# A routed two-expert layer: new order of the front, ScalarE copies the indices, one gather for the first slot

## What was changed

The engines' lists ahead of the experts are put in a new order. ScalarE makes all eight `y` tiles and adds the row sums to the x_new tiles, which GpSimd did; GpSimd makes the derived constants, which VectorE did. The transposed `y` tiles get four homes instead of two. The row-sum matmuls move to the end of TensorE's front. The rows of slot 0 come by one indirect transfer of whole rows, are reordered by two copies on ScalarE into `res0`, and transposed by TensorE. ScalarE copies the gather and scatter indices of each slot, which GpSimd did. Chunks 0 and 1 of expert 1 are loaded right after the last `y` store. Of TensorE's front only the new order of its end is shown; the old one stands in the code above. In VectorE's list the six `normalise` calls and the two blocks of constants leave their old places, and all other calls stay, in a new order; its end is shown.

```diff
-        yT = [at(f"yT{q}", [P, KT, P], f32, YT + 4 * KB * q) for q in range(2)]
+        yT = [at(f"yT{q}", [P, KT, P], f32, (YT, YT + 4 * KB, WLO + 40 * KB, WLO + 44 * KB)[q]) for q in range(4)]
...
-        ACT_Y, DVE_Y = (1, 2), (0, 3, 4, 5, 6, 7)
+        YT_HOME = (0, 1, 2, 3, 0, 1, 0, 1)
+        YT_AFTER_GATE = {4: 0, 5: 1, 6: 4, 7: 5}
+        SCALE2 = (1, 1, 2, 2, 3, 4, 5, 6)
...
+            def load_w1(c):
+                sp.wait_ge(s_lo, c + 1)
+                sp.dma_start(stage[:, CK * c:CK * (c + 1), :], w_t[:, 1, CK * c:CK * (c + 1), :]).then_inc(s_w[c], 16)
...
-            load_w0(0)
-            load_w0(1)
-            store_y(0)
-            store_y(1)
-            load_w0(2)
-            load_w0(3)
-            store_x_new(0)
-            store_x_new(1)
-            store_y(2)
-            store_y(3)
-            store_x_new(2)
-            store_x_new(3)
+            for c in range(NCH):
+                load_w0(c)
+            for i in range(TPB):
+                store_y(i)
             for i in range(TPB, NT):
                 store_y(i)
-            for i in range(TPB, NT - 2):
+            load_w1(0)
+            load_w1(1)
+            for i in range(NT - 2):
                 store_x_new(i)
             sp.wait_ge(s_qt, NT)
             for e in range(2):
                 load_bias(e)
-            for q in range(2):
-                sp.wait_ge(s_g[q], 16 * NQ)
-            with sp.Fori(1, E) as n:
+            load_w1(2)
+            load_w1(3)
+            with sp.Fori(2, E) as n:
...
-            def add_rowsum(i):
-
-
-                wait_y(pool, i)
-                pool.wait_ge(s_rs, i // TPB + 1)
-                pool.tensor_scalar(xt[:, i, :], xt[:, i, :], 1.0, rsum[:, i:i + 1], ALU.mult, ALU.add).then_inc(s_oa, 1)
...
-            add_rowsum(0)
-            add_rowsum(1)
...
             centre_q1(6)
-            for i in range(2, NT):
-                add_rowsum(i)
             for i in (NT - 2, NT - 1):
                 pool.wait_ge(s_oa, i + 1)
                 pool.dma_start(out_t[i], xt[:, i, :]).then_inc(s_sc, 16)
 
-            def gather(slot, q, step):
-
-                col = entry(pool, COL, slot, (E + 1) * SPE - 1)
-                pool.tensor_copy(gidx[:, q, :], qidx[:, bass.ds(col, 1), :].rearrange("p c b -> p (c b)")).then_inc(s_pool, 1)
-                pool.wait_ge(s_pool, step)
-                settle(pool)
+            def gather(q):
...
                 pool.wait_ge(s_ys[q], 16 * NT // 2)
-            pool.wait_ge(s_qidx, 1)
-            for b in range(NQ):
-                pool.indirect_dma_start(out=y_rows[0][:, b * QD:(b + 1) * QD], out_offset=None, in_=y_quarters[:, :],
-                                        in_offset=bass.IndirectOffsetOnAxis(ap=qidx[:, 0, b:b + 1], axis=0)
-                                        ).then_inc(s_g[0], 16)
-            pool.wait_ge(s_col, 1)
-            gather(1, 1, 1)
-            pool.wait_ge(s_tp, 1)
-            gather(2, 0, 2)
+            pool.wait_ge(s_idx, 1)
+            pool.indirect_dma_start(out=y_rows[0][:, :], out_offset=None, in_=y_dram[:, :],
+                                    in_offset=bass.IndirectOffsetOnAxis(ap=idx[:, 0:1], axis=0)).then_inc(s_g[0], 16)
+            pool.wait_ge(s_gi, 1)
+            gather(1)
+            pool.wait_ge(s_gi, 2)
+            pool.wait_ge(s_perm, 2)
+            gather(0)
             pool.wait_ge(s_oi, 16 * (NT - 2))
             pool.wait_ge(s_sc, 32)
 
             def step(slot, q, turn):
-                pool.wait_ge(s_tp, slot + 2)
-                gather(slot + 3, 1 - q, slot * 2 + 3)
-                col = entry(pool, COL, slot, E * SPE - 1)
-                pool.tensor_copy(sidx[:, q:q + 1], idx[:, bass.ds(col, 1)]).then_inc(s_pool, 1)
-                pool.wait_ge(s_pool, slot * 2 + 4)
+                pool.wait_ge(s_gi, slot * 2 + 3)
+                settle(pool)
+                gather(1 - q)
+                pool.wait_ge(s_gi, slot * 2 + 4)
                 pool.wait_ge(s_sc, slot * 16 + 32)
...
                 act.wait_ge(s_yt, i + 1)
-                if i >= 2:
-                    act.wait_ge(s_gate, i - 1)
-                act.activation(yT[i % 2][:, :, :], ps_y[:, :, :], ACT.Copy).then_inc(s_ye, 1)
+                if i in YT_AFTER_GATE:
+                    act.wait_ge(s_gate, YT_AFTER_GATE[i] + 1)
+                act.activation(yT[YT_HOME[i]][:, :, :], ps_y[:, :, :], ACT.Copy).then_inc(s_ye, 1)
+
+            def add_rowsum(i):
+
+                act.wait_ge(s_rs, i // TPB + 1)
+                act.wait_ge(s_y, i + 1)
+                act.activation(xt[:, i, :], xt[:, i, :], ACT.Identity, bias=rsum[:, i:i + 1]).then_inc(s_oa, 1)
 
...
+            std(1, 7, 1, 6)
             keep_yT(6)
-            std(1, 7, 1, 6)
+            normalise(7)
             keep_yT(7)
+            for i in range(NT):
+                add_rowsum(i)
 
             def evacuate_hi(slot, q):
 
                 act.activation(yT_hi[q][:, :, :], ps_y[:, :, :], ACT.Copy).then_inc(s_eh, 1)
 
-            act.wait_ge(s_tab, 1)
+            def pick_rows(slot, q):
+
+                col = entry(act, COL, slot, (E + 1) * SPE - 1)
+                act.activation(gidx[:, q, :], qidx[:, bass.ds(col, 1), :].rearrange("p c b -> p (c b)"),
+                               ACT.Copy).then_inc(s_gi, 1)
+
+            act.wait_ge(s_qidx, 1)
+            act.wait_ge(s_col, 1)
+            pick_rows(1, 1)
+            pick_rows(2, 0)
+            act.wait_ge(s_g[0], 16)
+            for h in range(HB):
+                act.activation(res[0][:, h * 512:(h + 1) * 512].rearrange("p (k q c) -> p k q c", q=NQ, c=QP),
+                               y_rows[0][:, :].rearrange("p (q k c) -> p k q c", q=NQ, c=QP)[:, h * KT // 2:(h + 1) * KT // 2],
+                               ACT.Copy).then_inc(s_perm, 1)
             act.wait_ge(s_tp, 1)
             evacuate_hi(0, 0)
+            act.wait_ge(s_tab, 1)
...
                 evacuate_hi(slot + 1, 1 - q)
+                pick_rows(slot + 3, 1 - q)
+                act.wait_ge(s_sc, slot * 16 + 16)
+                settle(act)
+                col = entry(act, COL, slot, E * SPE - 1)
+                act.activation(sidx[:, q:q + 1], idx[:, bass.ds(col, 1)], ACT.Copy).then_inc(s_gi, 1)
                 with act.If(nxt > 0):
                     for c in range(NCH):
...
-            def normalise(i):
-
-                if i >= 2:
-                    dve.wait_ge(s_ys[i % 2], 16 * (i // 2))
-                    dve.wait_ge(s_yt, i - 1)
-                dve.tensor_scalar(y[i % 2][:, :], xt[:, i, :], lnv[:, 1, AA, i:i + 1], lnv[:, 1, BB, i:i + 1],
-                                  ALU.mult, ALU.add).then_inc(s_yd, 1)
 
...
+            sign(0)
+            positions(0)
+            dve.wait_ge(s_iota, 1)
+            make_onehot(0)
             x_new(7)
             stats(1, 7, 6)
+            make_onehot(1)
+            slot_matrix(0)
             scales(1, 7, 1, 6)
-            normalise(7)
-            positions(0)
-            slot_matrix(0)
-            dve.wait_ge(s_iota, 1)
-            for i in range(TPB):
-                make_onehot(i)
+            make_onehot(2)
+            make_onehot(3)
             select(1)
-            read_rowsums(1)
+            sign(1)
+            read_rowsums(0)
             positions(1)
+            make_onehot(4)
+            make_onehot(5)
             slot_matrix(1)
             select(2)
-            for i in range(TPB, NT - 1):
-                make_onehot(i)
+            make_onehot(6)
+            sign(2)
             positions(2)
             slot_matrix(2)
-            make_onehot(NT - 1)
+            make_onehot(7)
 
             dve.wait_ge(s_idx_ps, 1)
...
             dve.wait_ge(s_spread, 1)
             dve.tensor_scalar(qidx[:, 0:E * SPE, :].rearrange("p c b -> p b c"), ps_r.rearrange("p (b c) -> p b c", b=NQ),
                               float(NQ), quarter[:, :], ALU.mult, ALU.add).then_inc(s_qidx, 1)
+            read_rowsums(1)
...
-            turn_rows(0, 1)
...
+            fold(7)
+            transpose_y(5)
+            gate(4)
+            transpose_y(6)
+            gate(5)
+            gate(6)
+            pe.wait_ge(s_xn, NT - 1)
+            pe.matmul(ps_i.rearrange("p (a b) -> p a b", b=E), ones_b[:, :],
+                      sel[:, NT:NT + 1, :].to_broadcast([P, SPE, E]), start=True, stop=False)
+            place_rows(0, 0, 2)
+            transpose_y(7)
             rowsums(0)
             counts(1)
             gate(7)
+            place_rows(0, 2, TPB)
             counts(2)
+            place_rows(1, TPB, NT - 1)
+            place_rows(2, NT - 1, NT)
+            keep_clock(2, ps[0][:, 512:1024])
             pe.wait_ge(s_abs, 1)
             for b in range(NQ):
                 last = pe.matmul(ps_r[:, b * E * SPE:(b + 1) * E * SPE], spread[:, b, :], tok_abs[:, :], start=True, stop=True)
             last.then_inc(s_spread, 1)
+            rowsums(1)
```

(197 more changed lines are left out.)

146 lines of the change are left out of this document (32 added, 114 removed).

## What the kernel has to compute

```python
def reference(x, ctx, g_xattn, g_ffn, x1_scale, x1_zp, x2_scale, x2_zp, W_gate, b_gate, W_e, b_e):
    q1 = fake_quant(layernorm(x), x1_scale, x1_zp)       # (2, 512, 1024)
    q2 = fake_quant(ctx, x2_scale, x2_zp)                # (2, 1024, 1024)
    x = x + tanh(g_xattn[0]) * (q1 @ q2)
    y = layernorm(x)
    logits = y @ W_gate + b_gate                         # 8 experts
    _, top = top_k(logits, 2)
    y_all = relu(einsum("bsd,edh->bseh", y, W_e) + b_e)  # W_e: (8, 1024, 1024)
    return x + tanh(g_ffn[0]) * take_along_axis(y_all, top[..., None], axis=2).mean(axis=2)
```

## Where the time went without the edit

| | |
|---|---|
| median of three runs | 371.9 us |
| the profiled execution's own time | 372.75 us |
| its span in the profile | 371.0 us |
| TensorE busy | 320.1 us (86%) |
| VectorE busy | 253.9 us (68%) |
| GpSimd busy | 198.1 us (53%) |
| ScalarE busy | 129.2 us (35%) |
| granted TensorE clock, mean | 0.934 of full |

### Profiler output for the unedited kernel

How to read it: one execution, slowest core, us unless ns; L and a number is a source line. 1 busy time by engine, 2 the same in 40 slices (tenths; PEclk the granted TensorE clock), 3 DMA queues, 4 the chain that set the end, 5 groups by cost and what they waited for, 6 DMA issues and landing times.

```text
span 371.0 us, 6691 instructions
## 1 busy us (share of the span) xinstructions
PE 320.1 (86%) x1602; PEld 241.0 (65%) x1612; DVE 253.9 (68%) x348; ACT 129.2 (35%) x109; POOL 198.1 (53%) x208
## 2 busy tenths in 40 slices
PE   4669887999668798599997999999999999999950
PEld 1224364577543586488885888887888888788840
DVE  3898997878975719639887593587553955695430
ACT  3865876453100263108361711360116310811100
POOL 4552451300426860467782686576566856766661
PEclk9699999999758899699999899999999999999985
DMA  6999385412262595957999799579656896714553
GB/s 233 414 408 391 144 335 233 170 57 85 112 259 72 188 406 215 324 112 168 368 342 408 182 307 324 116 189 409 171 113 160 255 357 137 175 46 99 119 121 57
DMA packets 20012, 81.46 MB, mean 220 GB/s; under 512 B 4256, under 2 KB 4256, under 8 KB 15904
## 3 DMA queue, kind: packets, MB, share of 16 engines
q1 hardware_dynamic: 12272, 57.71, 40.6%
q0 software_dynamic: 7584, 23.60, 27.8%
q10 hardware_dynamic: 144, 0.01, 0.0%
HBM read 62.43 MB, written 18.87 MB: 219 GB/s over the span
## 4 chain that ended last, share of the span: by engine, by line
PE 37%; DVE 25%; issue 11%; POOL 11%; DMA 6%; POOLq 3%; ACT 3%; DVEq 2%; ACTq 0%
PE ps L1222 30%; POOL y_rows L458 7%; DVE w_lo L835 5%; DMA y_rows<-y_scratch,gidx 4%; DVE st L695 4%; PE ps L1028 3%; POOLq L287 2%; POOL gidx L454 2%; DVE xt L759 2%; DMA par<-in_small_dram 2%; DVEq L287 1%; ACT w_hi L630 1%; PE ps_s L1080 1%; DVE onehot L820 1%; DVE res L990 1%
## 5 line engine op out<-in xcount | busy, mean ns | idle before, releaser
L458 POOL DMA_INDIRECT y_rows<-y_scratch,gidx x88 | 110.8, 1259 | 37.7 <-issue 19.8
L1222 PE MATMUL ps<-w_hi,yT_hi 128*128 x320 | 101.2, 398 | 13.4 <-DVE yT_lo L829 13.0
L1222 PE MATMUL ps<-w_hi,yT_lo 128*128 x320 | 100.9, 397 | 0.0
L1222 PE MATMUL ps<-w_lo,yT_hi 128*128 x320 | 100.6, 396 | 0.0
L616 ACT ACTIVATE yT_hi<-ps_y 128x1024 fp32r<-128x1024 f32 x21 | 21.5, 1025 | 168.7 <-DVE ps_y L958 104.4
L1222 PEld LDWEIGHTS ps<-w_hi,yT_hi 128*128 128x128 f32 x320 | 61.2, 192 | 28.6 <-issue 16.0
L835 DVE TENSOR_TENSOR w_lo<-stage,w_hi 128x2048 f32 (+1 forms) x32 | 71.1, 2274 | 0.1
L1222 PEld LDWEIGHTS ps<-w_hi,yT_lo 128*128 128x128 f32 x320 | 61.6, 192 | 13.1
L1222 PEld LDWEIGHTS ps<-w_lo,yT_hi 128*128 128x128 f32 x320 | 61.2, 191 | 12.9
L486 POOL DMA_INDIRECT out_dram<-res,sidx x20 | 32.6, 1632 | 51.9 <-DVE res L992 34.4
L630 ACT ACTIVATE w_hi<-stage 128x2048 f32 x28 | 51.9, 1909 | 13.5 <-DMA stage<-in_L_ffn_W_e_dram 13.5
(11 more groups left out here) (161 smaller groups left out, 259.4 us busy)
## 6 DMA issues: line engine op xcount, KB each, us to landing
stage<-in_L_ffn_W_e_dram SPq DMA_DIRECT2D x32, 1024.0 KB, 7.3
stage<-in_ctx_dram SPq DMA_DIRECT2D x16, 512.0 KB, 11.4
xt<-in_x_dram SPq DMA_DIRECT2D x8, 512.0 KB, 11.1
y_scratch<-y SPq DMA_DIRECT2D x8, 512.0 KB, 3.4
bias<-in_L_ffn_b_e_dram SPq DMA_DIRECT2D x8, 512.0 KB, 4.6
out_dram<-xt SPq DMA_DIRECT2D x6, 512.0 KB, 3.0
y_rows<-y_scratch,gidx POOLq DMA_INDIRECT x88
out_dram<-xt POOLq DMA_DIRECT2D x2, 512.0 KB, 7.8
```

The lines of the kernel that those rows point to most:

```text
L458: pool.indirect_dma_start(out=y_rows[q][:, b * QD:(b + 1) * QD], out_offset=None, in_=y_quarters[:, :], in_offset=bass.IndirectOffsetOnAxi ...
L1222: last = pe.matmul(ps[q][:, h * 512:(h + 1) * 512], lhs[q][:, k, :], w[:, bass.ds(woff + k * D + h * 512, 512)], start=(k == 0 and lhs is ...
```

## A guess before measuring

The prediction took 20 slots from about 123 us as bound by TensorE, and the front by a VectorE-TensorE chain. It summed 371.9 - 5 + 4 - 7.5 = 363.4 us and predicted 363.5 us, range 357 to 371.

## Measured

New time over old: 0.968, so faster.

The changed kernel takes 359.26 us (median of four runs, 358.4 to 363.53) against 372.04 us (four runs, 370.13 to 373.9). The ratio is 0.968, with a 95% interval of 0.9588 to 0.9771: 12.8 us less.

What follows compares the result with a forecast made beforehand.

Steps and rivals of the forecast that it cites:

- The front: Stretch ahead of the experts: work taken off VectorE's and TensorE's chain saves 5 us, token numbers spread near 106 us.
- the slots: First gap, before slot 2: an earlier gather removes TensorE's wait of about 6 us and a low clock, 7.5 us together.
- the first slot: From the spread to the first expert matmul: some 16.5 us in place of 12.5, so 4 us lost.
- row-sum blocks: Two blocks of 16 matmuls on TensorE, 1.7 us each, moved to the end of the front.
- The cut to 5 us: In the front: not all of the 8.3 us of moved work is on the chain, so 5 us was taken.
- The issues saved by gathering in one transfer: At slot 0: one gather saves three issues, some 3.8 us by their 1.26 us spacing.
- expert 1's early half: Before slot 2: half of expert 1 loaded early helps, with ScalarE's index copies, to remove the 7.5 us.
- The low clock behind that wait: TensorE's restart at a low clock after its wait before slot 2, priced at 1.5 us within the 7.5 us.
- The way to the other side: ScalarE's queue delays the front by VectorE's gain and weight loads reopen the gap later: 376 us; slower given 0.08.

## Looking back

### Why the prediction held in its total and missed in its steps

**The main cause.** The kernel is 12.8 us faster (372.04 to 359.26 us), and most of that comes from the edits of the front ahead of the experts: with everything behind the front undone the kernel took 361.87 us, 9.9 us less than the kernel before, and not clearly more than the changed one. The front is shorter because work left VectorE, the engine on its chain, and because the calls stand in a better order. Up to the point where the token numbers are spread, VectorE was busy for 91.0 us before and 79.8 us after, and that point moved from 110.3 to 97.0 us. With six normalisations put back on VectorE the kernel took 363.55 us, and with the derived constants on VectorE and the row-sum additions on GpSimd as well it took 365.13 us and the point stood at 105.4 us. In the measured times that is 5.9 us for the work that changed its engine. Of the 13.3 us in the profile it is between 4.6 and 8.3 us, since this point also moved by up to 3.9 us between kernels with the same front, whose granted TensorE clocks differed. The rest is put down to the order of the calls and TensorE's later row sums, which were not tried apart. The gain of 9.9 us is net: behind the shorter front 6.8 us were lost ahead of the first expert matmul, and 5.8 us were gained in the slots.

**The total.** The prediction was 363.5 us with a range of 357 to 371, and the time was 359.26 us. Its terms summed to 8.5 us; the traces show 14.4 us between the profiled spans. The front gave 8.3 us more than forecast and the slots 3.3 us more, the first slot lost 4.0 us more and the end 1.7 us that were in no term. That the total came within 4.2 us is in part luck: the misses had opposite signs.

**The front, forecast at 5 us, gave 13.3 us.** The step took six normalisations of 0.81 us and two row-sum blocks of 1.7 us, 8.3 us in all, and then cut it to 5. The mechanism was right for the moved work, and the term was too small. The row-sum blocks were mispriced, though to the other side: the row of 16 matmuls in 1.68 us was of the gate, and a block of 32 row-sum matmuls took 0.94 us. The cut to 5 us had no ground: VectorE was idle for only 19.3 of 110.3 us, and normalisations put back on it ahead of its seventh update of x, three of 0.81 us, made that update 2.2 us later. The constants were named and not priced: with them back as well the same update was 3.4 us later. The order of the calls had no term of its own beyond one-hots in VectorE's waits; it is the other 3.7 of the 7.2 us by which that update came sooner. And the stretching of VectorE's work by GpSimd was not seen: in the kernel before, while GpSimd added row sums from 98.25 us on, VectorE's comparison of 128 x 192 elements took 1.24 us and its product 1.17 us, against 0.35 and 0.36 us after. With the additions back on GpSimd they took 1.19 and 1.15 us. The Trainium skill, "SBUF — State Buffer", section "Who interferes with whom", says that a VectorE instruction with two SBUF inputs contends with a GpSimd instruction that reads SBUF, by an exclusive lock. These traces agree: the stretched ones have two SBUF inputs, and each took about as long as one of GpSimd's additions (1.16 us).

**The first slot, forecast to lose 4 us, lost 8.0 us.** The step said that the gather of slot 0 would wait in GpSimd's queue behind two stores of x_new, which wait for late row sums and four additions on ScalarE. That is what happened: the gather had its indices at 97.1 us and went out at 104.07. The missed part is the landing: 8.4 us from the start of the gather to its first reader, among the x_new and bias transfers and slot 1's gathers, where the kernel before needed 3.0 us from the start of its fourth gather. With the two stores put behind the gather, the first expert matmul came 12.8 us after the spread in place of 20.9, and the kernel took 355.52 us; 3.9 us of that gain went back in the slots. The issues saved by gathering in one transfer, forecast at 3.8 us against 2 us for the reordering and the transposes, did not show: with four gathers and the rest behind the front undone too, the same distance was 19.7 us, shorter than 20.9 us.

**The slots, forecast at 7.5 us, gave 10.8 us.** That the wait of 5.9 us before slot 2 would go was right (0.47 us after), and so was the reason that the rows of slot 2 come earlier. The reason given beside it, expert 1's early half, was wrong: with that half loaded late again, the wait was 0.45 us, the 20 slots took 222.9 us against 223.4, and the kernel 361.17 us (360.29 to 365.18), not apart from the changed one. The index copies are what counts inside the slots: with them back on GpSimd the slots took 227.8 us and the kernel 367.17 us. The low clock behind that wait was priced at 1.5 us, and the low clock at the first slot not at all; TensorE's own time in the slots fell by some 4.7 us, with a granted clock of 0.83 from 120 to 130 us and from 140 to 160 us before and 1.00 after. A copy of 128 x 4 indices on GpSimd takes 0.18 us alone and took 2.23 us in the kernel before, where it met VectorE's split of the weights; the gathers behind it were late by some 2 us. The larger part of the old wait, from 5.9 to 1.8 us, went with the new front alone. The traces suggest GpSimd as the reason, which was then further on when slot 0 began, so that its copy ran 1.5 us before the split; no run tests this by itself.

**The end, not in the sum, cost 1.7 us.** From the start of the last scatter to the end the kernels with the single gather took 11.8 to 12.0 us and those with four gathers 7.8 us; the scatter itself started 2.6 us sooner after the last matmul. The late load of expert 1 and GpSimd's index copies, each put back alone, left the 12 us as they were, so the single gather goes with it; why is open, and it was not put back alone. The nearest comparison is between two kernels with the index copies on GpSimd: with the single gather 367.17 us, with four gathers and expert 1's early half late 361.87 us. The single gather, which was meant to save time, seems to cost some 3 us in these profiles, 1.1 us ahead of the first expert matmul and 2.0 us at the end.

**The way to the other side** was that ScalarE, with eight normalisations and eight additions, would hold up the front. It did not: ScalarE was busy for 67.6 of the front's 97.0 us.

### What to carry to other kernels

When one engine stands on the chain for most of a stretch, compare its busy time, not single rows, with the length of the stretch: three normalisations of 0.81 us put back on VectorE made its seventh update of x 2.2 us later. Test each part of a change alone: the single gather rode along with a gain that other edits made. Look in such a stretch for instructions of the same form that sometimes take three times as long, and for what GpSimd does at that moment. When stores are made later, look at what stands behind them in the same queue: two store issues ahead of one gather cost 8 us at the first slot, and half of it survived to the end.

### What the runs showed of the hardware

Five profiled kernels have programs that are the same up to the spread, but for the time at which expert 1 is loaded, and they had the spread at 97.0 to 100.9 us. Up to VectorE's seventh update of x, at 68.0 to 68.2 us, they agree within 0.2 us; then the granted clock of TensorE differs while it is busy without a break. The eighth update came at 77.28 us in the changed kernel and at 78.89 us with expert 1's first half late, before the first load of expert 1 is issued (84.22 us). TensorE in the changed kernel, and in the one with the late half of expert 1 (columns: stretch, length, busy time and count, granted clock, DMA share, GB/s):

```profile
70.00:80.00 10.00, 9.93 (x77) 1.00 0.40 160
80.00:90.00 10.00, 9.81 (x106) 0.65 0.53 194
90.00:100.00 10.00, 8.08 (x105) 0.50 0.71 281
```

```profile
70.00:80.00 10.00, 9.93 (x61) 0.83 0.40 158
80.00:90.00 10.00, 10.00 (x72) 0.62 0.14 56
90.00:100.00 10.00, 8.13 (x112) 0.50 0.53 210
```

In both the clock fell from 2.4 to 1.2 GHz while TensorE was over 98% busy, with float32 transposes, gate matmuls of eight columns and bf16 matmuls in turn. In the kernel before it stood at 1.00 from 20 to 90 us and at 0.85 from 90 to 100 us. The spread came at 97.0 and 97.3 us in the two kernels whose clock stayed at 1.00 to 80 us, and at 98.8, 100.3 and 100.9 us in the three whose clock had fallen between 70 and 75 us. No edit behind the front explains the 3.9 us; that the clock is their whole cause is read from the traces and not tested. Differences of that size between two profiles can be read only within a stretch, and the order of the medians rests on four runs each.
